# One AV bank and paired AV steps, a third buffer of exponentials, three S2 banks, and S1 of the first unit moved into the first phase

## What was changed

AV has one bank instead of two, S2 three instead of two, and there are three buffers of exponentials instead of two. AV is done for two steps at once, in every eighth slot. The maxima's transposes move from an AV bank to the ring that the FFN uses. The S1 chunks of unit 0 run within blocks 6 to 13 of the first phase; q, k and w1 for it are loaded after block 3. The meeting of the engines is gone; in unit 0 the FFN begins at slot 35, and its first chunk is transposed at slot 33. S1 and T for a unit 32 are gone, all units run in one plan without a break between batches, and the four last output projections add their rows without waiting for each other, two of them from a buffer of exponentials. One buffer (`att`) instead of two holds the normalised heads. Tiles are placed in another order.

The diff, cut to its core:

```diff
-        pt = [sb(f"pt{i}", [P, HG, 512], F32, p2) for i in range(2)]
-        att = [sb(f"att{i}", [P, 512], F32, p2) for i in range(2)]
+        pt = [sb(f"pt{i}", [P, HG, 512], F32, p2) for i in range(3)]
+        qs += [sb("qs3", [P, 2, HG, 512], BF16, p2)]
+        att = sb("att", [P, 512], F32, p2)
...
-        bS2 = banks[2:4]
-        bAV = banks[4:6]
+        bS2 = banks[2:5]
+        bAV = banks[5]
...
+        AV_AT = 2
...
+        FFN0 = 35
...
+            first = FFN0 if u == 0 else 0
+            if u == 0:
+                total -= WORK["P"] + 2 * WORK["M"]
...
+        EARLY = list(range(6, 14))
+
+        def early_chunks(n, pair):
+
+            return [6 * EARLY.index(n) + 2 * pair + i for i in range(2)] if n in EARLY else []
...
-                if j == 0:
-                    act.wait_ge(av_done, NS * u + s + 1)
+                if j == 0 and NS * u + s >= 3:
+                    act.wait_ge(av_done, NS * u + s)
                 act.wait_ge(s2_ready, 48 * u + 4 * s + j + 1)
-                nc.scalar.activation(pt[s % 2][:, j, 0:nq], bS2[j % 2][:, 0:nq], ACT.Exp, scale=RS
+                nc.scalar.activation(pt[s % 3][:, j, 0:nq], bS2[(4 * s + j) % 3][:, 0:nq], ACT.Exp, scale=RS
...
+        def wo_rows(b, r):
+
+            if b == B - 1 and r >= 2:
+                return pt[0][:, r - 2, :].rearrange("p (t c) -> p t c", t=2)
+            return wob[r % 2][:, :, :]
...
+                    if u == U:
+                        add_wo(B - 1, r, add_done(ADD[(U - 1, "S1")]))
+                    else:
+                        add_wo(u // NG - 1, r, add_done(ADD[(u, k)] - 1))
...
+            for n in range(NB):
+                if n + 2 < NB:
+                    inverse_deviation(n + 2)
+                for k in range(4):
+                    third(n, k)
+                if n == NB - 1:
+                    for i in range(4):
+                        low_w(0, i, w1_hi, w1_split, w1h, w1l)
+                pool.wait_ge(slot_ready, n + 1)
+                settled()
+                for k in range(2):
+                    scatter(n, k)
+
+            pool.wait_ge(added, 16)
+            pool.wait_ge(s_outx, 16 * B)
+            for u in range(U):
+                b, g = u // NG, u % NG
...
+            def early(n, pair):
+
+                for i in early_chunks(n, pair):
+                    if i == 0:
+                        pe.wait_ge(qk_ready[0], 192)
+                    s1_chunk(0, i // HG, i % HG, 0, bT)
...
+                        if m == 4:
+                            early(n, 0)
...
-                pe.wait_ge(exp_done, 48 * u + 4 * s + j + 1)
-                bank = bS2[j % 2]
+                if u or s or j:
+                    pe.wait_ge(exp_done, 48 * u + 4 * s + j)
+                bank = bS2[(4 * s + j) % 3]
...
-                    o = mm(bAV[c][32 * j:32 * j + 32, q0 - 512 * c:512], vh[g % 2][:, kt, j, :], pt[s % 2][:, j, 0:nq],
+                    o = mm(bAV[32 * j:32 * j + 32, q0 - 512 * c:512], vh[g % 2][:, kt, j, :], pt[s % 3][:, j, 0:nq],
...
-                        if j == 3 and s > 0:
-                            av_step(u, s - 1, g)
-                        if slot == 1 and g:
-                            av_step(u - 1, NS - 1, g - 1)
...
+                    if slot == 4 * HG:
+                        pe.wait_ge(m_rows[1], 16 * MROWS * (u + 2))
+                    s2_chunk(u, s, j, g)
+                    if u + 1 < U:
+                        s1_chunk(u + 1, s, j, g1, bS1)
+                    if u == 0 and slot == 0:
+                        places(NB - 1)
+                    if slot % 8 == AV_AT:
+                        for t in (s - 2, s - 1):
+                            if t >= 0:
+                                av_step(u, t, g)
+                            elif u:
+                                av_step(u - 1, NS + t, (u - 1) % NG)
+                    for k, lo, hi in slices(u, slot):
+                        part(u, k, lo, hi)
+            for t in (NS - 2, NS - 1):
+                av_step(U - 1, t, NG - 1)
             for r in range(4):
-                pe.wait_ge(att_split, att_value(B - 1, 1, r // 2))
-
-                s, v = f_end(B - 1, FU - 2 + r) if r < 2 else (f_act, (B + 1) * FA + r - 1)
-                pe.wait_ge(s, v)
-                for i in range(WORK["W"]):
-                    o = wo_pass(ringF[r % 2], r, i)
-                o.then_inc(f_ready, 1)
+                part(U, f"W{r}", 0, WORK["W"])
 
 
 # ---- launch: one core; inputs and outputs as the reference has them ----
```

More of the change, by code:

```diff
@@ L274, in layer_kernel @@
         WO_AT = [["W0"], ["W1", "W2"], ["W3"], []]
[L275 to L292, removed]
@@ L294, in f_full, with parts_of @@
-        def f_full(b, g, k):
-            return b * FU + USE[(g, k)] + 1
+        def parts_of(u):
+            b, g = u // NG, u % NG
+            wo = WO_AT[g] if b else []
+            nxt = ["T"] if u + 1 < U else []
+            top = ["M0"] if u + 1 < U else []
+            if u == 0:
+                return ["M1", "M0", "P", "H0", "H1", "H2", "H3", "S0", "T", "S1"]
+            return ["H0", "M1", "H1", "H2", "H3"] + wo + top + ["S0"] + nxt + ["S1"]
+        USES = [(u, k) for u in range(U) for k in parts_of(u)] + [(U, f"W{r}") for r in range(4)]
@@ new lines, in layer_kernel, with by_act, f_end, f_full @@
+        USE = {uk: n for n, uk in enumerate(USES)}
+        def by_act(k):
+            return k[0] in "HW"
+        def f_end(n):
+            u, k = USES[n]
+            if k[0] == "M":
+                return mp_ready, 1 + 2 * u + (1 if k == "M1" else 2) + 1
+            mine = by_act(k)
+            count = sum(by_act(kk) == mine and kk[0] != "M" for _, kk in USES[:n + 1])
+            return (f_act, count) if mine else (f_dve, count)
+        def f_full(u, k):
+            return sum(kk[0] != "M" for _, kk in USES[:USE[(u, k)] + 1])
@@ L297, in layer_kernel, with chunk_use @@
+        def chunk_use(u):
+            return USE[(u - 1, "T")] if u else USE[(0, "P")]
         ringF = banks[6:8]
         bS1 = banks[0:2]
-        bS2 = banks[2:4]
-        bAV = banks[4:6]
[L302 to L312, removed]
+        bS2 = banks[2:5]
@@ L315, in layer_kernel, with f_bank, add_done @@
+        bAV = banks[5]
+        def f_bank(u, k):
+            return ringF[USE[(u, k)] % 2]
+        ADDS = [uk for uk in USES if uk[1][0] in "SW"]
+        ADD = {uk: n for n, uk in enumerate(ADDS)}
+        def add_done(n):
+            return 16 + 16 * (n + 1)
         STEP2 = [(0, k) for k in range(4)] + [(1, k) for k in range(8)]
@@ L331, in widths, with plan @@
             n2 = [512 * (c_ + 1) - max(P * k_, 512 * c_) for c_, k_ in STEP2]
-            return n2[s], 512 if kc < qt // 4 else P * (qt % 4 + 1), n2[s - 1] if s and j == HG - 1 else 0
+            return n2[s], 512 if kc < qt // 4 else P * (qt % 4 + 1), n2[s - 2] + n2[s - 1] if slot % 8 == AV_AT else 0
+        AV_AT = 2
         ATT0, ATT1 = 20, 4
-        M_AT = {"M1": 1, "M0": 25}
-        def plan(g):
-            parts = [k for gg, k, _ in USES if gg == g and not (g == NG - 1 and k == "S1")]
+        FFN0 = 35
+        def plan(u):
+            g = u % NG
+            parts = parts_of(u)
             total = sum(WORK[k[0]] for k in parts)
@@ L360, in plan, with schedule @@
                 extra -= cut
+            if u == 0:
+                fill[1] += WORK["M"]
+                fill[25] += WORK["M"]
+                fill[FFN0 - 2] += WORK["P"]
             return parts, fill
-        def schedule(g):
-            parts, fill = plan(g)
-            slots, ends, k, done = [], dict(M_AT), 0, 0
+        def schedule(u):
+            parts, fill = plan(u)
+            slots, ends, k, done, late = [], {}, 0, 0, 0
             for slot, room in enumerate(fill):
-                got = [(m, 0, 1) for m, a in M_AT.items() if a == slot]
+                got = []
+                extra = min(late, 2) if room else 0
+                room, late = room + extra, late - extra
+                if slot == NS * HG - 1:
+                    room = 1000
                 while room and k < len(parts):
+                    if done == 0 and slot < NS * HG - 1:
+                        if k >= 2 and slot < ends[parts[k - 2]] + 2 or parts[k] == "M0" and slot < 18:
+                            late += room
+                            break
                     n = min(room, WORK[parts[k][0]] - done)
@@ L507, in _ @@
+            for k in range(4):
+                sp.wait_ge(q_stored[k], 16 + 16 * NB)
+            sp.wait_ge(v_stored, 16 + 16 * 4 * NB)
+            sp.wait_ge(s_outx, 16 * B)
             for i in range(2):
                 sp.wait_ge(x_ready[i], 16 * B)
[L509 to L522, removed]
@@ new lines, in _ @@
+                if g == 1 and b + 1 < B:
+                    sp.wait_ge(w2_split, 4 * (b + 1))
+                    load_w1(b + 1)
+                pack(u, 0)
+                if u + 1 < U:
+                    store_max(u + 1, 0, (u + 1) % NG)
```

(102 more changed lines are left out.)

594 lines of the change are left out of this document (234 added, 360 removed).

## The computation

```python
xn = _layernorm(x)                                   # x: (8, 1024, 256) float32
x = x + attn(xn) + ffn(xn)

def attn(x):                                         # 16 heads of 16
    qkv = x @ w_qkv                                  # per head: q, k, v
    scores = jnp.einsum('...hqd,...hkd->...hqk', q, k) / np.sqrt(d_model)
    scores = jnp.where(jnp.tri(seq_len, dtype=bool), scores, -1e30)
    out = jnp.einsum('...hqk,...hkd->...qhd', jax.nn.softmax(scores, axis=-1), v)
    return out.reshape(*out.shape[:-2], d_model) @ w_o

def ffn(x):                                          # 8 experts, 2 per token, capacity 1024
    logits = relu(x @ rw1 + rb1) @ rw2 + rb2
    vals, ids = jax.lax.top_k(logits, 2); probs = softmax(vals)
    ...                                              # place in the expert by a cumulative count
    disp = zeros((E, CAP, C)).at[ids_f, pos_c].add(xr * keep[:, None])
    h = relu(einsum('enc,ech->enh', disp, ew1) + eb1[:, None, :])
    eo = einsum('enh,ehc->enc', h, ew2) + eb2[:, None, :]
    return the two rows of each token, weighted by probs, summed
```

## Baseline

| what | before |
|---|---|
| median of 3 runs | 1834.78 us (1833.71 to 1835.95) |
| the profiled execution: time, span | 1835.39 us, 1833.6 us |
| busy share PE, PEld, DVE, ACT, POOL | 95%, 60%, 76%, 63%, 46% |
| S1 matmuls (L1358) | x1584, 528.9 us, mean 334 ns |
| S2 matmuls (L1369) | x1536, 518.1 us, mean 337 ns |
| AV matmuls (L1390) | x3072 (8 records a step), 327.3 us |
| exponentials (L861, ACT) | x1536, 746.8 us, mean 494 ns |
| indirect DMA issue (L717, POOL) | x64, mean 1593 ns |
| TensorE busy, 410 to 415 and 415 to 420 us | 3.23 and 0.02 of 5 us |
| TensorE busy, 455 to 460 us; clock | 5.00 of 5 us; 0.55 |
| TensorE busy, 1810 to 1815 us, 1815 to 1820, 1820 to 1825 | 0.00, 1.03 and 4.45 of 5 us |

### One profiled run, no edit

One profiled execution on the slowest core, in us unless ns is written; L12 is line 12 of the kernel. 1 busy time (PEld: TensorE's weight loads), 2 busy tenths in 40 slices (PEclk: granted clock), 3 DMA queues, 4 the chain that ended last, 5 costly groups with the idle time before them and its releaser, 6 DMA issues. The chain is left out here.

```text
span 1833.6 us, 36070 instructions
## 1 busy us (share of the span) xinstructions
PE 1751.1 (95%) x12166; PEld 1105.4 (60%) x12166; DVE 1388.1 (76%) x4133; ACT 1162.8 (63%) x2435; POOL 837.7 (46%) x834
## 2 busy tenths in 40 slices
PE   4999999996999999999999999999999999999995
PEld 3777777771565565556655665565556556655653
DVE  5676666658788788878887887888788878878883
ACT  3455554551777777766667777777666667777772
POOL 5455555554443543353444345443534444454333
PEclk9999999995999999999999999999999999999997
DMA  9565555475455635445444546354454446463653
GB/s 306 182 201 162 172 162 171 151 173 147 68 102 82 113 65 104 73 91 100 71 89 79 111 78 113 69 105 74 91 95 76 78 77 114 73 115 67 111 83 55
DMA packets 162632, 203.88 MB, mean 111 GB/s; under 512 B 27195, under 2 KB 136387, under 8 KB 162320
## 3 DMA queue, kind: packets, MB, share of 16 engines
q1 hardware_dynamic: 137136, 178.69, 43.3%
q0 software_dynamic: 25312, 22.90, 8.2%
HBM read 118.84 MB, written 94.96 MB: 117 GB/s over the span
## 5 line engine op out<-in xcount | busy, mean ns | idle before, releaser
L861 ACT ACTIVATE pt<-bank 128x512 f32<-128x512 f32 (+3 forms) x1536 | 746.8, 494 | 390.2 <-PE bank L1369 362.4
L1131 DVE CUSTOM_DVE_ANT_0 bank<-bank,causal 128x128 f32<-128x128 f32 (+3 forms) x1056 | 519.3, 498 | 203.2 <-PE bank L1358 181.8
L1358 PE MATMUL bank<-ks,qs 96*128 96x512 bf16 (+3 forms) x1584 | 528.9, 334 | 23.3 <-DVE mxB L1131 8.8
L1369 PE MATMUL bank<-qs,ks 98*128 98x512 bf16 (+3 forms) x1536 | 518.1, 337 | 12.8 <-ACT pt L861 10.3
L1134 DVE TENSOR_REDUCE mxB<-bank 128x1 f32<-128x512 f32 x528 | 354.7, 688 | 53.7 <-PE bank L1358 48.7
L1369 PEld LDWEIGHTS bank<-qs,ks 98*128 98x128 bf16 x1536 | 148.6, 97 | 310.8 <-ACT pt L861 221.5
L687 POOL TENSOR_SCALAR_AFFINE_SELECT pt<-pt 128x512 f32<-128x512 f32 x256 | 167.4, 654 | 352.6 <-ACT pt L861 351.4
L1390 PE MATMUL bank<-pt,vh 128*32 128x512 f32 (+3 forms) x3072 | 327.3, 498 | 0.0
L1358 PEld LDWEIGHTS bank<-ks,qs 96*128 96x128 bf16 x1584 | 156.7, 99 | 74.7 <-DVE mxB L1131 36.7
L710 POOL TENSOR_TENSOR hl<-hf,hh 128x512 fp32r<-128x512 f32 x128 | 162.9, 1278 | 35.0 <-ACT hh L902 34.8
L1254 PE MATMUL bank<-w2l,hh 128*128 128x256 f32 x512 | 173.4, 339 | 0.0
(11 more groups left out here) (158 smaller groups left out, 3243.0 us busy)
## 6 DMA issues: line engine op xcount, KB each, us to landing
ks<-qk_parts SPq DMA_DIRECT2D x204, 128.0 KB, 4.4
qs<-qk_parts SPq DMA_DIRECT2D x204, 128.0 KB, 7.1
qk_parts<-qst SPq DMA_DIRECT2D x64, 384.0 KB, 2.6
wstage<-in_L_ffn_ew_dram SPq DMA_DIRECT2D x18, 1024.0 KB, 6.3
vh<-v_ones SPq DMA_DIRECT2D x33, 512.0 KB, 3.6
v_ones<-vst SPq DMA_DIRECT2D x64, 256.0 KB
out_dram<-wob POOLq DMA_DIRECT2D x36, 256.0 KB, 4.5
xd<-disp SPq DMA_DIRECT2D x33, 272.0 KB, 8.7
```

Of the source, the lines that this page charges most:

```text
L861: nc.scalar.activation(pt[s % 2][:, j, 0:nq], bS2[j % 2][:, 0:nq], ACT.Exp, scale=RS).then_inc(exp_done, 1)
L1131: nc.vector.tensor_tensor_reduce(bank, bank, causal[:, 512 - nk:512], 1.0, LOWEST, ALU.add, ALU.max, accum_out=dst).then_inc(s1_max, 1)
L1358: o = mm(bank[:, 0:nk], qs[g][0:KR, qt // 4, j, P * (qt % 4):P * (qt % 4 + 1)], ks[g][0:KR, kc, j, 0:nk], start=True, stop=True)
L1369: o = mm(bank[:, 0:nq], ks[g][0:KR + MROWS, kt // 4, j, P * (kt % 4):P * (kt % 4 + 1)], qs[g][0:KR + MROWS, c, j, q0 - 512 * c:512], start ...
```

## Timing with the edit

The kernel now needs 5.0% more time.

The changed kernel takes 1926.97 us (median of 4 runs, 1922.59 to 1928.93), the kernel before 1834.97 us beside it: a ratio of 1.0499, 95% interval 1.0485 to 1.0514. The forecast was 1,773 us.

A forecast was written before the change was run, and what follows sets the result against it. TensorE was taken as the bound from about 490 to 1,780 us. Terms of -32 (pairing), -16 (between phases), -8 (last unit) and about -5 us (late adds) summed to -61 us: 1,773 us, range 1,747 to 1,803.

The forecast's parts named there:

- 32 less: Steady units: 48 us saved by pairing AV steps, less 16 us charged for delayed exponentials and masks; net -32 us.
- extra buffers return little: 160 us stretch: TensorE is busy 157.36, so buffers alone return less than the 2.6 us it idles.
- Pairing, -48 us and +16 us: AV steps: half of 384 no longer lose 0.25 us each, -48 us; tighter slots cost 0.5 us in 32 units, +16.
- GpSimd, charged 16 us: A pair's second step has two slots, not three, for exponentials and GpSimd's mask: 0.5 us in each of 32 units.
- the strongest way to slower: GpSimd: 128 subtractions of 1,278 ns each delay a mask and pair, 164 us against 77 gained, about 1,922 us; slower 0.03.
- Between the phases, -16 us: 413 to 457 us: 44 us of TensorE waiting go, but S1 chunks, unfilled first slots and late masks take some back.
- 15 us for the first unit's S1: First phase: 48 S1 chunks moved into it lengthen it by 0.334 us spans each, about 15 us.
- the first masks stand behind the last scatters: Unit 0 on GpSimd: masks queue behind the last eight scatters, some 13 us at 1,593 ns, 5 of them covered.
- The end, -13 us: Last unit: S1 for a nonexistent unit falls away, some 8 us; last 24 us: unchained adds save about 5 us.

## Looking back

### Why the prediction was wrong

**The main cause.** The kernel became 92 us slower because TensorE had to wait for three things that the sum of the forecast has at nothing. The rows of the next FFN chunk are needed earlier in a unit but are still asked for behind the loads of q and k: asked for first, the kernel took 52.4 us less. The x of a block in the first phase is asked for behind all the early loads of the second: asked for first, 27.6 us less. And with AV in pairs, two S1 banks are too few behind a burst: with a third, on top of the first repair, 42.0 us less. With all three put right, the last scatters between the masks and AV still in pairs, the kernel took 1805.81 us, 121.2 us less than the changed kernel and 29 less than the kernel before. The 33 us that are then left to the forecast lie where the pairing was to show: from the second unit to the last this kernel took 1265.2 us and the kernel before 1261.9, so 3 us more where the forecast had booked 32 less. With the maxima's transposes moved from the FFN ring to the AV bank as well, 10 us of them come back (1795.81 us).

**What bounds the kernel: right before, and wrongly carried over.** The forecast read from 157.36 busy us of 160 that TensorE is the bound, and concluded that extra buffers return little. The first is so. But VectorE was not far behind: it was busy 128.57 us of the same 160, and a slot's 512-column maximum takes 688 ns while TensorE issues such a slot in 0.68 to 0.69 us. With AV in pairs VectorE idled up to 1.70 us behind a burst of 1.92 us. A third S1 bank left that as it was, but it took away TensorE's own waits for a free S1 bank, 32.4 us over the run, more than half of them at the end of a unit, behind its last long burst (13.4 of the 22.1 us between 580 and 1,700 us); 2.9 us are left. Which buffer matters was also missed: the change gave S2 a third bank, and taking it away again cost 1.2 us, within the spread; giving the bank to S1 instead brought 42.0 us with pairs, and nothing with single steps.

**Pairing, -48 us and +16 us: the step that failed.** The 0.25 us that an AV step loses between shapes is there: S2 follows 1.86 us after the start of a pair of 512-column steps, against 1.00 us after each single one (0.14 us saved a pair), and the 0.31 us from the start of an S1 matmul of 512 columns to AV, of which the columns are some 0.21, are spent once instead of twice. The Trainium skill, TensorEngine Tiling (Array Packing), section Key Properties, says that a change of tiling mode drains TensorE; the trace agrees with that, at about 0.24 us a step. What was wrong was to book this saving on TensorE as time of the kernel. With AV done step by step and all else of the change kept, the kernel took 1841.87 us, 85.1 us less. Part of that is the late chunk, which the plan for single steps avoids by itself. In two kernels with three S1 banks and all loads in order that differ only in pairing and in the plan made for it, the paired one took 1805.81 us and the single one 1809.81: 4 us of the 48. TensorE is then busy 152.4 us of 160 with pairs and 156.3 us with single steps. It waits longer with pairs, for evictions of the output projections (8.6 us over the run) and for the low parts of w2 (6.3 us) among others, which the single one does not wait for. The remainder of the lost gain is not traced.

**GpSimd, charged 16 us and named as the strongest way to slower: beside the point.** The forecast feared masks held up by subtractions of 1,278 ns. In the changed kernel AV waited for a mask three times, 10.4 us in all, and none of it in the steady units: the long one, 7.5 us, is the first AV of unit 0. The forecast did name 1,922 us as what this way would give, and the time is near it, but by chance.

**The FFN chunk's rows: not in the sum at all, 52.4 us.** The new plan has units without an output projection transpose the next chunk in slots 24 to 27; in the kernel before that came in slots 42 to 46 of such a unit. The request stayed behind the loads of q and k. The wait itself is 34.1 us in nine units, and behind it the granted clock is near its lower level (0.54 from 1,170 to 1,175 us, around the end of one such wait), so the loss is larger than the wait. The forecast moved the consumer and has no term for when its load is asked for.

**Between the phases, -16 us: the right size, hidden by a load.** The forecast expected 44 us to go and 28 us to come back. It counted 15 us for the first unit's S1 in the first phase; between the transposes of two blocks three apart 73.9 us passed instead of 71.7, so about 0.7 us a block and an estimated 5.6 us for eight blocks; the 334 ns that it counted for each S1 are the length of a record, and the starts follow more closely. But the loads that this needs were asked for all at once ahead of x of block 6, and TensorE stood still for 19.7 us. With x asked for first, the second unit's transpose of the late maxima came at 487.4 us instead of 501.0 in the kernel before, 13.6 us earlier although it stands some 2 us later in its unit, near the 16 forecast; with the scatters between the masks as well, and AV step by step, it came at 480.6. That the first masks stand behind the last scatters was forecast (8 us); moving them between the masks brought 8.9 us, 4.8 of it in unit 0. The 1,593 ns that the forecast took for a scatter belong to another indirect transfer; the eight scatters take 9.9 us, and 5.0 us of low parts of w1 stand ahead of them.

The Trainium skill, DMA: Bandwidth & Descriptors, section Queues, rings and completion order, says that on each DMA engine descriptors are consumed in ring order. The traces agree: the x behind the early loads took 16.3 us to land against a median of 4.4, and the chunk's rows took 8.8 us behind the loads of q and k and 3.6 us ahead of them (medians). But that is only half of the delay. SyncE issues the loads one by one, the 24 early ones in 11.8 us, so that this x was asked for at 143.2 us; with x ahead, at 131.0. Spreading the loads but leaving them ahead of x moved the first unit 2.0 us forward, putting x ahead of them 20.6 us.

**The maxima's transposes in the FFN ring: not in the sum, about 20 us.** The second FFN tile of a unit now goes into the bank that the first one has just filled, and TensorE waits up to 1.1 us in each of 32 units for ScalarE to empty it, 30.4 us in all. With AV step by step, a bank of their own (taken from S2) brought 19.9 us.

**The end, -13 us: right.** From the last unit's transpose of the late maxima to the end of the span it takes 54.2 us after (1924.4 - 1870.2) and 70.8 us before (1833.6 - 1762.8): 16.6 us less, some 2 of it because that transpose stands later in its unit. How much of it is the S1 that fell away and how much the adds that no longer wait for each other was not tried; neither was the third buffer of exponentials by itself.

**The change mended.** With single AV steps, the maxima in their own bank, the chunk's rows and x asked for first and the scatters between the masks, the kernel took 1786.94 us, 0.9732 of the kernel before (0.9716 to 0.9748). What is good in the change is its ends; the pairing is what it could have done without.

### What to carry to other kernels

A saving on the bounding engine counts only if nothing makes that engine wait in its place. Work gathered into a burst leaves the engine that is fed idle meanwhile and behind afterwards: count the banks that the bounding engine can fill in the slots right behind the burst. When a plan moves a consumer earlier, look up where its load stands in the DMA queue; a load asked for early is harmless only behind the loads that are needed sooner. And in a ring of two banks each user waits for the one before its neighbour to be emptied: a small user put between two large ones makes the second wait for the first.

### What the runs showed that was not expected

A third bank for S2 and ScalarE changed 1.2 us, the same bank for S1 and VectorE 42.0 us, although ScalarE is the engine with the 1,536 exponentials. The third S1 bank did not shorten VectorE's idle time behind a burst, 1.70 us with two banks and with three. Spreading 4.7 MB of loads over four blocks brought the first unit 2.0 us forward, placing them behind x 20.6 us. And a wait of 4.5 us was followed by 5 us in which a pair of AV steps took 2.97 us instead of 1.92, the granted clock of 1,170 to 1,175 us being 0.54.
